# Transposing the rounded rows by DMA instead of on TensorE, with a new order at the head and a split last product

## The diff under test

The TensorE transposes of `qx` and ScalarE's copies to `xqT` are gone: SyncE issues a transposing DMA from `qx` to `xqT`, between the loads of `x_res`. VectorE refills `qx`, and the dense product reads `xqT`, when that DMA has landed. At the head, the first token tile is loaded ahead of the constants, weight block e (up to 5) is loaded when token tile e has landed (before: blocks 0 and 1 after tiles 2 and 3, and no condition after), both copies of the fourth tile stand ahead of the fifth tile's norm and statistics' copies, and five weight blocks have their half 0 first. At the end, the last 512 columns of the dense product are made as two products of 256 columns, in two PSUM banks, each evicted and searched for its maximum by itself.

```diff
-HEADE = 4
+HEADE = 5
...
-            inc(sync.dma_start(ident[:, :], d_ident[:, :]), "cL", 16)
-            inc(sync.dma_start(neg[:, :], d_neg[:, :]), "cL", 16)
             for t in range(NT):
                 inc(sync.dma_start(xbuf[t][:, :],
                                    d_xatt[128 * t:128 * (t + 1), :]),
                     f"xL{t}", 16)
+                if t == 0:
+                    inc(sync.dma_start(ident[:, :], d_ident[:, :]), "cL", 16)
+                    inc(sync.dma_start(neg[:, :], d_neg[:, :]), "cL", 16)
...
-            for b in range(NT):
+            def xres_load(b):
                 sync.wait_ge(S_("tS"), 4 * b + 4)
                 sync.wait_ge(S_("tV"), 4 * b + 4)
                 inc(sync.dma_start(
                     xr_tile(b), d_xres[128 * b:128 * (b + 1), :].rearrange(
                         "p (h c) -> p h c", h=2)), f"xrL{b}", 16)
-                if b == 2:
-                    sync.wait_ge(S_("qMM"), NJ)
-                    inc(sync.dma_start(kq[0][:, :], d_kq[0:128, :]), "kqL0", 16)
+
+            def l_transpose(b):
+                sync.wait_ge(S_("lQ"), b + 1)
+                inc(sync.dma_start_transpose(
+                    xqT[:, 2048 * b:2048 * (b + 1)].rearrange(
+                        "p (c n) -> p c n", c=NC), qx[:, :]), f"lT{b}", 16)
+
+            xres_load(0)
+            xres_load(1)
+            sync.wait_ge(S_("qMM"), NJ)
+            inc(sync.dma_start(kq[0][:, :], d_kq[0:128, :]), "kqL0", 16)
+            xres_load(2)
+            for b in range(5):
+                l_transpose(b)
+                xres_load(b + 3)
+            l_transpose(5)
...
+            l_transpose(6)
+            l_transpose(7)
...
-                if e == 0:
-                    g.wait_ge(S_("xL2"), 16)
-                elif e == 1:
-                    g.wait_ge(S_("xL3"), 16)
+                if e < NW:
+                    g.wait_ge(S_(f"xL{e}"), 16)
...
-            for t in range(NT):
+            for t in range(4):
                 norm(t)
                 if t >= 1:
+                    at_evac(t - 1)
+            at_evac(3)
+            for t in range(4, NT):
+                norm(t)
+                if t >= 5:
...
-                if r >= 3 and (r - 3) % 4 == 0 and (r - 3) // 4 < NT:
-                    l_evac((r - 3) // 4, 0)
-                if r >= 4 and (r - 4) % 4 == 0 and (r - 4) // 4 < NT:
-                    l_evac((r - 4) // 4, 1)
...
-                    v.wait_ge(S_("lT"), 2 * b)
+                    v.wait_ge(S_(f"lT{b - 1}"), 16)
...
-            for t in range(1, NT):
+            for t in range(1, 4):
+                stats(t)
+                at_evac(t - 1)
+            at_evac(3)
+            stats(4)
+            for t in range(5, NT):
...
-            wt(v, h_ev)
-            h_y2 = inc(v.reduce_max(cc(C_YM[k % 2] + 3), tt[k % 2][:, 1536:2048],
-                                    AX.X), "vS")
+            for h2 in range(2):
+                v.wait_ge(S_("yMM"), 4 * NT + h2)
+                cs = slice(1536 + 256 * h2, 1792 + 256 * h2)
+                h_ev = inc(v.scalar_tensor_tensor(
+                    tt[k % 2][:, cs], pF[3 + h2][:, 0:256], cc(C_SX[k]),
+                    bqb[:, cs], ALU.mult, ALU.add), "yEv")
+                wt(v, h_ev)
+                h_y2 = inc(v.reduce_max(cc(C_YM[k % 2] + 3 + h2),
+                                        tt[k % 2][:, cs], AX.X), "vS")
...
-                        tn.wait_ge(S_("lEv"), 2 * k + 2)
+                        tn.wait_ge(S_(f"lT{k}"), 16)
...
+            def y_last():
+                k, u = NT - 1, 3
+                w = kq[u].rearrange("p (f c n) -> p c f n", f=4, c=NC, n=128)
+                for h in range(2):
+                    if h == 0:
+                        tn.wait_ge(S_("yEv"), 4 * NT - 4)
+                    else:
+                        tn.wait_ge(S_("sEx"), NG)
+                    for c in range(NC):
+                        mm = tn.matmul(pF[3 + h][:, 0:256],
+                                       xqT[:, 2048 * k + 128 * c:
+                                           2048 * k + 128 * (c + 1)],
+                                       w[:, c, 2 * h:2 * h + 2, :],
+                                       start=(c == 0), stop=(c == NC - 1))
+                    inc(mm, "yMM")
...
-                    r = sl - P0 - 7
-                    if half == 1 and r >= 0 and r % 4 == 0 and r // 4 < NT:
-                        l_transpose(r // 4, 0)
-                    if (half == 1 and r >= 1 and (r - 1) % 4 == 0
-                            and (r - 1) // 4 < NT):
-                        l_transpose((r - 1) // 4, 1)
```

More of the change, by code:

```diff
@@ L135, in build_program @@
     C_SX = [252 + t for t in range(8)]
-    C_YM = [260 + 4 * i for i in range(2)]
+    C_YM = [260, 262]
     C_SY = [268 + t for t in range(8)]
@@ L370, in l_round @@
                                  bias=MAGIC, scale=cc(C_RR[b])), "lZ")
[L372 to L375, removed]
             def y_round(k):
@@ L618, in _ @@
                         l_mean(b, h_bn)
-                if Y0 <= f:
+                if Y0 <= f < NS - 1:
                     k, u = (f - Y0) // 4, (f - Y0) % 4
@@ L649, in _ @@
             k = NT - 1
-            wt(v, h_ev)
-            h_y2 = inc(v.reduce_max(cc(C_YM[k % 2] + 3), tt[k % 2][:, 1536:2048],
-                                    AX.X), "vS")
+            for h2 in range(2):
[7 more added lines that the diff above has]
+                                        tt[k % 2][:, cs], AX.X), "vS")
             wt(v, h_y2)
-            h = inc(v.reduce_max(cc(C_YM[k % 2]), cc(C_YM[k % 2] + 1, 3), AX.X),
+            h = inc(v.reduce_max(cc(C_YM[k % 2]), cc(C_YM[k % 2] + 1, 4), AX.X),
                     "vS")
@@ L790, in p_part @@
                     inc(mm, "pMM")
[L792 to L801, removed]
             def y_part(k, u, c0, c1):
@@ L835, in _ @@
                 q_part(j, 0, NC)
-                if j < HEADE:
+                if j < 4:
                     a_transpose(4 + j)
@@ L850, in _ @@
                         p_part((sl - P0) // 4, (sl - P0) % 4, c0, c1)
-                    else:
+                    elif sl < NS - 1:
                         y_part((sl - Y0) // 4, (sl - Y0) % 4, c0, c1)
+                    elif half == 0:
+                        y_last()
                     if half == 0 and 1 <= sl <= NG:
```

## The program it belongs to

```python
x = x + attn(layernorm(x)) # qkv = x @ w_qkv.T ; att = softmax(q @ k.T * hd**-0.5)
                           # over the 16 heads of a token ; (att @ v, regrouped) @ w_proj.T
xn = layernorm(x)
y = fake_quant(xn, 8, -1) @ fake_quant(kernel, 8, 0) + fake_quant(bias, 8, -1)
x = x + fake_quant(relu(y), 8, -1)
# fake_quant: scale = amax/127 along the axis; clip(round(x/scale), -127, 127)*scale
# x: 1 x 8192 x 2048 f32, w_qkv 6144 x 2048, w_proj and kernel 2048 x 2048
```

## The kernel as it stood

| | |
|---|---|
| time, median of 3 runs | 694.22 us (693.73 to 694.78) |
| the profiled execution: its time, and its span on the slowest core | 693.81 us, 692.3 us |
| TensorE (PE) busy | 633.1 us, 91% of the span |
| VectorE (DVE) busy | 352.0 us, 51% |
| ScalarE (ACT) busy | 250.8 us, 36% |
| chain that ended last: PE, ACT, DVE, issue | 79%, 8%, 7%, 4% |
| projection matmuls (line 784), dense matmuls (line 818), busy | 124.1 us, 111.2 us |
| transposes of `qx` (line 799), 128 of them, busy | 10.9 us, after 15.6 us of idle TensorE |
| loads of `x_res`, 1 MB each, issue to landing | 5.3 us |

### Its profile

One profiled execution on the slowest core, in us unless ns is written; L12 is line 12 of the kernel. 1 busy time (PEld: TensorE's weight loads), 2 busy tenths in 40 slices (PEclk: granted clock), 3 DMA queues, 4 the chain that ended last, 5 costly groups with the idle time before them and its releaser, 6 DMA issues.

```text
span 692.3 us, 10316 instructions; the slowest of 8 cores (687.5 to 692.3 us)
## 1 busy us (share of the span) xinstructions
PE 633.1 (91%) x3712; PEld 322.3 (47%) x3712; DVE 352.0 (51%) x552; ACT 250.8 (36%) x501; POOL 34.6 (5%) x68
## 2 busy tenths in 40 slices
PE   0499999999999999999999997977987999999993
PEld 0354454554545454444445554544544544444441
DVE  3744344544455340101014577567767665566757
ACT  3851124323333321010104656557665643211121
POOL 0101000000000011111001000000000000000000
PEclk9999999999999999999999999899998999999997
DMA  8997789899999999999617115011101183111213
GB/s 249 262 214 159 153 210 212 191 184 229 227 192 215 206 168 163 156 166 158 97 29 122 62 62 172 12 62 62 60 3 62 62 267 160 61 62 62 122 62 121
DMA packets 20835, 95.11 MB, mean 137 GB/s; under 512 B 2353, under 2 KB 2353, under 8 KB 16945
## 3 DMA queue, kind: packets, MB, share of 16 engines
q0 software_dynamic: 9216, 33.56, 32.9%
q1 hardware_dynamic: 11570, 60.90, 26.8%
HBM read 111.21 MB, written 16.79 MB: 185 GB/s over the span
## 4 chain that ended last, share of the span: by engine, by line
PE 79%; ACT 8%; DVE 7%; issue 4%; DMA 1%; DVEq 0%; ACTq 0%; SPq 0%
PE pF L697 48%; PE pF L818 15%; PE pF L784 8%; ACT Ebuf L339 3%; PE pH L715 2%; DVE cols L543 2%; ACT zb L359 1%; PE pH L799 1%; DVE cols L501 1%; ACT zb L369 1%; DMA xbuf<-x_att 1%; DVE qx L555 1%; PE pF L732 1%; PE pF L733 1%; ACT aTT L349 1%
## 5 line engine op out<-in xcount | busy, mean ns | idle before, releaser
L697 PE MATMUL pF<-aT,wqb 128*128 128x512 bf16 x1536 | 338.2, 380 | 4.4 <-ACT aT L311 4.4
L697 PEld LDWEIGHTS pF<-aT,wqb 128*128 128x128 bf16 x1536 | 149.2, 98 | 179.7 <-issue 6.8
L784 PE MATMUL pF<-wpq,qT 128*128 128x512 bf16 x512 | 124.1, 389 | 4.0 <-DVE xr L529 4.0
L818 PE MATMUL pF<-kq,xqT 128*128 128x512 bf16 x512 | 111.2, 379 | 0.7 <-DVE xr L529 0.7
L818 PEld LDWEIGHTS pF<-kq,xqT 128*128 128x128 bf16 x512 | 49.9, 98 | 60.3 <-issue 0.9
L784 PEld LDWEIGHTS pF<-wpq,qT 128*128 128x128 bf16 x512 | 48.6, 100 | 54.4 <-issue 9.3
L339 ACT ACTIVATE Ebuf<-pF,cols 128x128 bf16<-128x128 f32 x128 | 45.4, 371 | 54.2 <-DVE cols L506 54.2
L455 DVE CAST vT<-pF 128x512 bf16<-128x512 f32 x16 | 11.1, 692 | 80.8 <-PE pF L697 80.8
L455 DVE CAST kT<-pF 128x512 bf16<-128x512 f32 x16 | 11.1, 692 | 64.9 <-PE pF L697 64.9
L565 DVE SCALAR_TENSOR_TENSOR tt<-pF,cols,bqb 128x512 f32<-128x512 f32 x32 | 24.0, 751 | 37.9 <-PE pF L818 37.8
L266 POOL DMA_DIRECT2D wqb<-wqkv x48 | 26.0, 543 | 311.9 <-PE pF L697 293.9
(11 more groups left out here) (70 smaller groups left out, 581.1 us busy)
## 6 DMA issues: line engine op xcount, KB each, us to landing
wqb<-wqkv POOLq DMA_DIRECT2D x48, 512.0 KB, 9.4
wkf<-wkT SPq DMA_DIRECT2D x16, 1024.0 KB, 10.3
xbuf<-x_att SPq DMA_DIRECT2D x8, 1024.0 KB, 16.7
kq_spill<-kqt SPq DMA_DIRECT2D x16, 512.0 KB, 9.7
wpq<-wp POOLq DMA_DIRECT2D x16, 512.0 KB, 11.5
xr<-x_res SPq DMA_DIRECT2D x8, 1024.0 KB, 5.3
kq<-kq_spill SPq DMA_DIRECT2D x4, 2048.0 KB, 13.0
out<-xr SPq DMA_DIRECT2D x7, 1024.0 KB, 4.3
```

Source lines behind the costliest of these rows:

```text
L697: mm = tn.matmul(pF[QBANK[j]][:, :], wqb[e % NW][:, 128 * c:128 * (c + 1)], aT[:, 8192 * h + 512 * c: 8192 * h + 512 * (c + 1)], start=(c ...
L784: mm = tn.matmul(pF[f % 2][:, :], sT[:, 2048 * b + 128 * m: 2048 * b + 128 * (m + 1)], wpq[u][:, 512 * m:512 * (m + 1)], start=(m == 0), s ...
L818: mm = tn.matmul(pF[y % 4][:, :], xqT[:, 2048 * k + 128 * c: 2048 * k + 128 * (c + 1)], w[:, c, :, :], start=(c == 0), stop=(c == NC - 1))
```

## Timing with the edit

The kernel now needs 1.8% less time.

The changed kernel takes 681.92 us (median of 4 runs, 680.61 to 682.94) against 694.05 us, a ratio of 0.9823 (95% interval 0.9804 to 0.9841): 12.1 us less.

What follows compares the result with a forecast made beforehand. TensorE was taken to bound most of the kernel, but not the stretch where attention, projection and rounding run side by side. Gains of 13 + 3.5 + 0.6 + 1, about 18 us, gave 676 us, range 665 to 688.

Steps and rivals of the forecast that it cites:

- The chain through the integers, the transposes and the copy: Where attention, projection and rounding overlap: DMAs take 2.6 us off the chain for each of five tiles, about 13 us.
- The three later tiles: Where TensorE is nearly full: each tile loses two transposes, about 1.2 us, together 3 to 4 us.
- The head: Kernel head: fourth tile's copy no longer behind a norm, about 3 us; weights share the DMA; counted 1 us.
- The last product in two: Kernel end: split product hides up to half of the last eviction, 0.76 us, and of its maximum: 0.6 us.
- The way to the other side: Rounding loop: a transposing DMA over 23.8 us delays VectorE; at 30 us per tile about 720 us; slower: 0.10.

Runs made afterwards that it cites:

- the dummy work: The whole change, with 128 TensorE transposes of the identity and 16 ScalarE copies to an unused tile put back at the old places: 688.77 us, ratio 0.9920.

## Looking back

### Why the prediction was right, and where its steps were not

The forecast was 676 us, range 665 to 688, and faster; the kernel takes 681.9 us instead of 694.1. The main cause: in the stretch where attention, projection and rounding run side by side, TensorE had the transposes of a tile's rounded integers ahead of the next attention group's scores, and stood idle there until VectorE had made the integers: 15.3 us in five waits of about 3.1 us. With the transposing DMAs these waits are gone, and the stretch from the first projection matmul to the first dense one went from 173.2 to 157.2 us (middle of the eight cores). VectorE's waits for scores fell by as much, from 28.4 to 12.1 us. That it is the place and not the work was shown by keeping all transposes on TensorE and all copies on ScalarE, but half a slot later in TensorE's order: 677.6 us, and 158.1 us for that stretch.

*The chain through the integers, the transposes and the copy, counted as 2.6 us for each of five tiles.* The size was met: from one tile to the next the slowest core took 21.2 us instead of 23.8. But that was luck, since the reason was only half right. I added up the lengths of the removed pieces, two transposes of 0.61 us and a copy of 0.92, as if the work were the cost. Of the 16.0 us, 15.1 come without removing a piece. What the sum should have started from is the wait of TensorE for the integers, which one row of the waits gives as 15.3 us. The scores stood behind that wait, and VectorE waited for them. The stretch won more than five times 2.6 us, in part because the slowest core's first two distances from tile to tile before were 26.3 and 25.2 us, at a lower granted clock, which the sum did not have.

*The three later tiles.* Counted as 3.5 us, they gave nothing that can be seen in the dense stage: a quarter takes 3.49 us before and 3.51 after. Of their six groups of eight transposes, three stood before the first dense matmul on the slowest core, and their share is in the 16.0; three left the dense stage. But there a block of dense weights came late: TensorE waited for one on all eight cores, 0.4 to 3.0 us, and 2.6 us on the slowest. On that core it was the fourth block, which is loaded when a projection quarter frees its place; it landed 17.9 us after its issue. Over all eight cores the longest load of such a block took 14.1 to 15.7 us before and 15.3 to 18.1 after. With TensorE's transposes kept and placed later, the loads being issued at nearly the same times, it took 14.3 to 16.1; with the transposing DMAs alone 15.7 to 19.0, a transposing DMA having been issued some 2.7 us behind the last load. That points at the transposing DMA; a run with it held back was not made, so it is not shown.

*The head, counted as 1 us of gain.* It lost 2.5 us. The failed step is the price of letting weights share the DMA with the first token tiles: I put 2 us against a gain of 3. With the old gates for the weight loads put back, and all else of the change kept, the first projection matmul came at 388.9 us instead of 395.2, and the kernel took 675.2 us. So the gates cost 6.3 us, and the new order of copies with five blocks first, and the first tile ahead of the constants, gained 3.8 together. The trace of before had the warning: the DMA engines moved 324 to 336 GB/s from 9 to 16 us, with token tiles alone, and 242 to 270 from 20 to 35 us, with weights beside them. The new gates let the first weight block in some 8 us earlier, and on the slowest core of each run the last token tile took 42.2 us from its issue to its landing, against 34.9 before and with the old gates.

*The last product in two, counted as 0.6 us of gain.* It lost 0.4 us. The first half was ready early, but VectorE runs in its own order, and had the 2.34 us pass of the tile before in front of it. When that was over the second half was ready too, and two evictions and two maxima (2.01 us) are longer than one of each (1.64). That pass stood there before the change too, 2.34 us right ahead of the last eviction.

*The way to the other side, a transposing DMA of over 23.8 us, at 30 us for each tile a time of about 720 us.* (By its own numbers it is 724: five times 6 us on 694.) It lands in 3.7 us. The one exception took 17.1 us, behind 6 MB of weights on its queue, and cost VectorE 3.7 us in a place where TensorE had work.

Added up on the middle of the cores: 16.0 won, less 2.5 at the head, 0.4 at the tail and about 0.6 in the dense stage (0.02 us in each of 32 quarters), is 12.5 us; 12.1 were measured, on the slowest core. So the forecast of 18 us was 6 us too high, and the head, forecast at 1 us of gain, is the largest part of that.

### What to carry to other kernels

Before moving work to another engine, ask in which place of its engine's fixed order the work waits, and for whom; moving it behind work that is ready can bring as much as removing it (15.1 of 16.0 us here). A condition that lets a load start earlier is not free when the loads beside it are the ones awaited: the new gates cost 6.3 us here. Splitting the last product to overlap its eviction helps only if the evicting engine is free when the first half is ready.

### What the runs showed of the hardware that was not expected

TensorE's granted clock fell after some of its waits, and not after others. Before, the stretch of 116 us has a clock of 0.96 on four cores and 0.99 on the other four, and those at 0.96 needed 174.6 to 177.0 us from the first projection matmul to the first dense one, the others 171.6 to 171.9. On the slowest core, core 3, eight transposes took 1.01 us right after the first, second and fifth wait for the integers, and 0.61 after the third and fourth, with waits of 2.96 to 3.21 us throughout; on its chain eight projection matmuls took 3.41 us after the first wait and 2.52 after the second, where 1.73 is usual. By the two groups of cores an estimate is that 3 to 5 us of what the slower four lost hang on the clock; no run separates it. With the same work placed so that TensorE's waits for the integers shrink from 3.1 to 0.9 us, the clock is 1.00 on all eight cores and the stretch 158.0 to 158.3. With the dummy work it is 1.00 on all eight too, though TensorE waits there five times, up to 1.9 us. In the changed kernel three cores are at 0.97 and need 157.2 to 157.3 us, no more than the others (157.1 to 158.9), so a lower clock did not cost time there. What makes the clock fall after one wait and not after the next is open.

A transposing DMA of 128x2048 two-byte elements from SBUF to SBUF, 0.5 MB, lands in 3.7 us; an ordinary load of 1 MB from HBM lands in 6.2 us in the same kernel. The Trainium skill (Advanced Engine Details and Errata, section X-Bar Transpose (TRN2)) says that transposing DMAs are as fast as regular ones. This trace nearly agrees: the sixth transposing DMA, with no other packets beside it, began to move about 1.2 us after its issue and then moved at 287 to 294 GB/s; token tiles alone moved at 324 to 336, so it was slower by about a tenth. The transposes move as small packets: those under 512 B went from 2353 to 18993, which is 2080 for each tile.
